# Fetches of turned squares moved from SyncE's queue to GpSimd's, and two first weight loads put in sequence, in a transformer kernel on 8 cores

### Which function is being tuned?

```python
def layer(x, context, ...):            # x: (64, 128, 128), context: (64, 77, 96)
    x = attention(layer_norm(x, g1, b1), layer_norm(x, g1, b1), Wq1, Wk1, Wv1, Wo1, bo1) + x
    x = attention(layer_norm(x, g2, b2), context, Wq2, Wk2, Wv2, Wo2, bo2) + x
    h, gate = split(layer_norm(x, g3, b3) @ W1 + b1f)       # 2 x 512
    return h * gelu(gate) @ W2 + b2f + x

def attention(x, ctx, Wq, Wk, Wv, Wo, bo):                  # 16 heads of 64
    q, k, v = heads(x @ Wq), heads(ctx @ Wk), heads(ctx @ Wv)
    return merge(softmax(q @ k.T * 64 ** -0.5) @ v) @ Wo + bo
```

### What was edited?

Two things. The second half of the first layer's query and key weights is loaded by SyncE right behind the first half, ahead of the other loads, instead of by ScalarE. And the fetch of unit 1 of each batch is issued by GpSimd, in the step after that of its turning, behind the normalization of that step, instead of by SyncE right behind the store. The fetch of unit 0 stays where it was.

```diff
@@ block.sync
             load_x(0)
             load_raw(0, 0, 0)
+            load_raw(0, 0, 1)
             load_x(1)
             load_wv(0, 0)
             load_x(2)
@@ block.sync, in each step
                     store_squares(*unit)
                     if q:
                         fetch_squares(L, n, b, q - 1)
-                    if q == BY_SQUARES[n] - 1:
-                        fetch_squares(L, n, b, q)
@@ block.gpsimd
+            def fetch_squares(L, n, b, q):
+
+                squares, j_rows, ab = PHASES[n].squares, PHASES[n].J, att_batch(L, n, b)
+                pool.wait_ge(stored[q], 16 * stores(q, ab))
+                if ab:
+                    pool.wait_ge(pv, 2 * (ab - 1) + q // 2 + 1)
+                for j in range(squares):
+                    rows = min(SQUARE, (j_rows - j * SQUARE + 15) // 16 * 16)
+                    pool.dma_start(pt_sq[j * SQUARE:j * SQUARE + rows, q * SQUARES:(q + 1) * SQUARES],
+                                 turns[q * P:(q + 1) * P, j].rearrange("(i c) x -> c i x", c=SQUARE)[0:rows]).then_inc(moved[q], 16)
+
             for S in STEPS:
                 unit = unit_at(S - EXP_LAG)
                 if unit:
@@ block.gpsimd, behind the normalization of the step
+                unit = unit_at(S - SQUARES_LAG - 1)
+                if unit and unit[3] == 1:
+                    fetch_squares(*unit[:4])
@@ block.scalar
             act.dma_start(par_sb[:], par).then_inc(par_in, 16)
-            cols = CHUNKS // 2 * (P + SELF.E)
-            act.dma_start(raw[:, cols:2 * cols], wqk[0][0, 1]).then_inc(raw_in[1], 16)
```

### What did one profiled run look like?

One profiled execution on the slowest core, in us unless ns is written; L12 is line 12 of the kernel. 1 busy time (PEld: TensorE's weight loads), 2 busy tenths in 40 slices (PEclk: granted clock), 3 DMA queues, 4 the chain that ended last, 5 costly groups with the idle time before them and its releaser, 6 DMA issues.

```text
span 419.0 us, 10582 instructions; the slowest of 8 cores (413.7 to 419.0 us)
## 1 busy us (share of the span) xinstructions
PE 409.9 (98%) x3446; PEld 370.1 (88%) x3446; DVE 327.7 (78%) x812; ACT 316.6 (76%) x1311; POOL 171.2 (41%) x220
## 2 busy tenths in 40 slices
PE   7999999999999999999999999999999999999997
PEld 6979898988899999888988899898889999888897
DVE  2499989798877977875679987888987798787654
ACT  1389787878878888787367978797887889878722
POOL 2524664345232456542103547443533234635220
PEclk9599999999999999999999999999999999999999
DMA  7914323323333333343120423321333222223201
GB/s 193 265 68 141 100 77 103 95 72 97 95 119 96 96 109 108 109 120 109 52 88 2 150 91 102 103 78 50 104 106 121 72 70 87 75 92 97 69 2 52
DMA packets 46822, 40.13 MB, mean 96 GB/s; under 512 B 6256, under 2 KB 41072, under 8 KB 46768
## 3 DMA queue, kind: packets, MB, share of 16 engines
q1 hardware_dynamic: 46480, 38.92, 30.6%
q10 hardware_dynamic: 288, 0.54, 0.5%
HBM read 24.24 MB, written 15.20 MB: 94 GB/s over the span
## 4 chain that ended last, share of the span: by engine, by line
PE 85%; DVE 6%; POOL 3%; ACT 2%; issue 2%; DMA 2%; SPq 0%; DVEq 0%; POOLq 0%
PE ot_ps L794 13%; PE ot_ps L806 12%; PE it_ps L632 10%; PE it_ps L634 9%; PE it_ps L633 9%; PE sc_ps L632 7%; PE sc_ps L633 6%; PE sc_ps L634 6%; PE tr_ps L769 6%; DMA raw<-in_wqk 2%; PE it_ps L652 2%; PE tr_ps L821 2%; PE ot_ps L821 1%; PE it_ps L692 1%; DVE w_lo L967 1%
## 5 line engine op out<-in xcount | busy, mean ns | idle before, releaser
L619 POOL TENSOR_TENSOR probs<-probs,rrec 128x308 f32<-128x308 f32 (+1 forms) x128 | 111.5, 872 | 187.6 <-DVE rrec L1090 185.7
L914 ACT ACTIVATE probs<-sc_ps,nmax 128x128 f32<-128x128 f32 (+1 forms) x512 | 170.8, 355 | 10.2 <-DVE nmax L1059 9.9
L914 ACT ACTIVATION_READ_ACCUMULATOR probs<-sc_ps,nmax 128x1 f32 x512 | 109.4, 214 | 0.0
L967 DVE TENSOR_TENSOR w_lo<-it_ps,w_hi 128x312 fp32r<-128x312 f32 (+1 forms) x128 | 73.1, 577 | 22.2 <-ACT w_hi L888 21.8
L888 ACT CAST w_hi<-it_ps 128x312 fp32r<-128x312 f32 (+1 forms) x128 | 64.7, 508 | 30.5 <-PE it_ps L634 26.7
L1059 DVE TENSOR_REDUCE nmax<-sc_ps 128x4 f32<-128x308 f32 (+1 forms) x128 | 73.2, 572 | 4.6 <-PE sc_ps L634 4.1
L806 PE MATMUL ot_ps<-wo_sb,ot 128*128 128x128 f32 x512 | 64.7, 275 | 0.0
L806 PEld LDWEIGHTS ot_ps<-wo_sb,ot 128*128 128x128 f32 x512 | 62.6, 191 | 2.2
L794 PE MATMUL ot_ps<-pt_sq,v_sb 128*64 128x128 f32 (+1 forms) x1024 | 63.0, 276 | 0.0
L794 PEld LDWEIGHTS ot_ps<-pt_sq,v_sb 128*64 128x64 f32 (+1 forms) x1024 | 55.2, 137 | 5.8 <-issue 4.1
L632 PE MATMUL sc_ps<-w_hi,xt_hi 128*128 128x312 f32 (+1 forms) x128 | 51.6, 403 | 0.0
(11 more groups left out here) (98 smaller groups left out, 747.2 us busy)
## 6 DMA issues: line engine op xcount, KB each, us to landing
pt_sq<-turns SPq DMA_DIRECT2D x192, 64.0 KB, 2.0
turns<-sq SPq DMA_DIRECT2D x32, 256.0 KB, 2.1
turns<-sq SPq DMA_DIRECT2D x32, 192.0 KB, 1.9
wo_sb<-in_wo SPq DMA_DIRECT2D x4, 512.0 KB, 6.9
raw<-in_wqk SPq DMA_DIRECT2D x8, 224.0 KB, 5.3
raw<-in_w SPq DMA_DIRECT2D x8, 128.0 KB, 2.4
pt_sq<-turns SPq DMA_DIRECT2D x32, 32.0 KB, 2.0
raw<-in_wqk SPq DMA_DIRECT2D x8, 128.0 KB, 2.6
```

The source lines that it names most:

```text
L619: nc.gpsimd.tensor_tensor(pr, pr, rrec[:, k % PRING, :].unsqueeze(2).to_broadcast([P, HG, J]), ALU.mult).then_inc(probs_normed, 1)
L914: ins = nc.scalar.activation(probs[:, k % PRING, t, 0:ph.J], sc_ps[k % 2][:, t * ph.JP:t * ph.JP + ph.J], ACT.Exp, bias=nmax[:, k % PRING, ...
L967: nc.vector.tensor_tensor(w_lo[:, w_slot(g), cols], src[:, 0:ph.HI * ph.GJ], w_hi[:, w_slot(g), cols].bitcast(F32), ALU.subtract).then_inc ...
```

### What were the times without the change?

| | |
|---|---|
| time, median of 3 runs | 422.13 us (422.05 to 422.46) |
| profiled execution: its own time / span of slowest core | 420.79 us / 419.0 us |
| spans of cores 0 to 7 | 414.8, 413.7, 415.8, 416.5, 416.1, 416.5, 413.8, 419.0 us |
| mean granted clock of TensorE | 1.000, but core 6 0.999 and core 7 0.988 |
| core 7, granted clock 7 to 10 / 10 to 14 / 14 to 20 us | 0.92 / 0.50 / 0.52 |
| busy on core 7: TensorE, its weight loads | 409.9 us (98%), 370.1 us (88%) |
| VectorE, ScalarE, GpSimd | 327.7 us (78%), 316.6 us (76%), 171.2 us (41%) |
| SyncE, one issue of a fetch (L503): least, median, most | 302, 429, 1895 ns |
| a fetch, from issue to landing, median | 2.0 us |
| values of the batch that is fetched about 57 us are weighed from | 64.12 us |

### What was predicted before the run?

TensorE was taken to bound the kernel nearly everywhere, busy 409.9 of 419.0 us. The sum was 422.1 - 1.3 (gap) - 1.0 (clock) + 0.3 (steps with splits) = 420.1 us, range 416.8 to 428.5.

### What happened to the run time?

Run time went up by 3.5%.

The changed kernel takes 436.95 us (median of 4 runs, 436.13 to 438.30), against 422.09 us before: 14.9 us more, a ratio of 1.0353 (95% interval 1.0331 to 1.0375). That is slower, and outside the predicted range. Its profiled execution took 436.96 us and has spans of 428.2 to 435.1 us; all eight cores are longer than they were.

What follows compares the result with a forecast made beforehand.

Steps and rivals of the forecast that it cites:

- The fetch fits where no split falls: GpSimd between normalizations, from 58.4 to 60.54 us: four issues at SyncE's 429 ns take 1.7 us and fit without a split.
- the steps with splits cost 0.3 us in all: GpSimd's steps where a split of 1.9 us also falls: an allowance of 0.3 us added to the kernel time.
- the 2.00 us of idling: GpSimd's idle time ahead of the normalization at 57.35 us, cited as room for the fetch issues.
- The price of an issue: GpSimd's time per fetch issue, taken as SyncE's 429 ns; 112 issues in all, four or three per batch.
- The rival: GpSimd's issues at about 1 us delay normalization, VectorE and TensorE, 0.25 us per batch: 428 us; slower had 0.39.
- Moving the fetches buys nothing directly: TensorE shows no wait for fetched squares, whose SyncE fetches land after 2.0 us; no direct gain.
- The start gains 1.3 us for the gap and 1.0 us for the clock: Kernel start: sequential weight halves remove TensorE's 1.43 us idling, and core 7's half clock from 10 us may stay away.

### Why was the prediction wrong?

**The cause.** The forecast was 420.1 us, and 436.95 us was measured. The changed kernel is 14.9 us slower because GpSimd's issues of the fetches take its time in order, ahead of work that others wait for. 112 issues hold it for 61.7 us, and VectorE's wait for normalized probabilities rose from 2.7 to 17.7 us on core 1. With the fetches left on SyncE and GpSimd made to clear a scratch tile for the same 61.4 us at the same points, the kernel took 434.7 us against 420.8: 14 us, without GpSimd moving any data. "Room" is the time from the normalization ahead of the fetch to the next one in the kernel before, less GpSimd's other work in it; "hold" is what the issues take. Holding GpSimd only in the 14 of 32 places with less than 1.2 us of room kept 10.9 us of that. TensorE's clock adds to it: only two of 32 cores, in four runs, kept a mean granted clock of 0.999 or more, and these took 428.5 and 431.7 us; the three cores at 0.980 or 0.984 took 435.1 to 436.5 us.

**The fetch fits where no split falls, and the steps with splits cost 0.3 us in all.** This is the step that failed. One place was read and taken for all, and at that place the wrong gap: the 2.00 us of idling stand ahead of the normalization in front of the fetch. Between that one and the next GpSimd has a split of 1.9 us and idled 0.23 us, so the room was 0.25 us, and the normalization slipped by 1.93 us on core 1. The price of an issue was the smaller error: 429 ns was assumed, from SyncE, and 556 ns on average was measured, 2.2 us for four. With 429 ns the overruns would still sum to about 16 us (an estimate from the room of each place), where 0.3 us was allowed. The room varies from 0 to 2.8 us between batches, and is below 1.2 us in seven of the sixteen batches of a layer. There the next normalization slips by the hold less the room, 1.1 to 1.95 us; where the room is 2.1 us or more it slips by 0.1 us at most, the last batch of a layer apart. Over the two layers of core 1 the overruns sum to 23.9 us by the gaps of the trace before, and a good part is caught up by the next units: with GpSimd only held, at the same places, the delay against the kernel before grew by 11.5 us from core 1's first normalization to its last. In the three batches of the first layer with a split behind the fetch the slips are 1.93, 1.63 and 1.59 us, 5.2 us together.

**The rival: if an issue costs about 1 us, the normalization comes 1.9 us late and the time is 428 us.** Its chain was right: a late normalization, then VectorE's turning, then TensorE. Its condition was not needed: it left out the split that stands between the fetch and that normalization, and with the split 556 ns are enough for the same 1.9 us. Its price of 0.25 us in each of 32 batches (8 us) was too low: the holds alone cost 14 us, 0.44 us per batch.

**What the prediction did not have.** GpSimd also makes the deviations for the next rows. At the end of each layer the fetch stands ahead of them. On core 2 the time between the two layers' normalizations grew from 34.1 to 35.5 us, and that from the last normalization to the end from 24.4 to 25.8 us; with GpSimd held at the seven places of little room alone it was 34.0 and 24.6 us. So each layer end costs some 1.4 us. At 170 us on core 1 the chain of waits runs through fetch, splits, normalization and deviation before TensorE gets its rows (start, duration, what):

```profile
167.60 0.53 POOL pt_sq L619 x2
168.13 0.51 issue
168.64 0.51 POOL pt_sq L619
169.15 0.63 POOL wv_hi L607
169.78 0.07 issue
169.85 1.28 POOL wv_lo L609
171.14 0.66 POOL probs L629
...
172.16 1.04 POOL rstd L576
...
174.13 0.60 DVE xn L1059 x2
...
174.87 1.09 PE it_ps L705 x4
```

**Moving the fetches buys nothing directly.** Right: TensorE waited at most 2.9 us for squares on any core before. It also costs a second, smaller sum. With the fetches on GpSimd and the old start the kernel took 438.7 us, 4 us more than with the clears alone (3.3 us by the ratios to the kernel before), and TensorE waited 3.7 to 6.4 us for fetched squares, by core, against 0 to 3.2. The late place alone is not it: issued by SyncE one step later the kernel took 421.8 against 420.8 us, no measurable difference. Late place and late GpSimd together fit these 4 us, but that is not shown: no run separates them from what the queue itself may add. The landing does not tell the two queues apart: 2.2 us, median, from GpSimd, and 2.2 us for the like fetches that SyncE still issues in the changed kernel (2.0 to 2.1 in the kernel before). The Trainium skill, "DMA: Bandwidth & Descriptors", section "Anatomy of one DMA — SWDGE (gpsimd) path", puts most of a fixed 2 us into the completion and calls descriptor generation small; the landing agrees, while 512 to 750 ns of GpSimd per issue was not small here.

**The start gains 1.3 us for the gap and 1.0 us for the clock.** That the drop of the clock may stay away with the gap closed was right. The sum of 2.3 us came out near by luck: with the two weight halves in sequence and nothing else changed, the kernel took 418.8 us against 420.8, ratio 0.9964 (0.9933 to 0.9995). Of its two terms the gap was worth almost nothing by itself. The wait of TensorE for the first half went (0 to 1.4 us, by core), but cores with a mean granted clock of 0.999 or more took 414.5 us on average, against 414.6 in the kernel before. TensorE waits for normed rows instead: 2.1 to 3.0 us on five of eight cores, where seven of eight had waited at most 1.6. These rows come behind the addition of biases on GpSimd, which starts at 15.3 us on average over the cores with either order. In the changed kernel it starts at 16.0, and on core 3 GpSimd waited 2.54 us for the biases where it had waited 0.83 us. So nearly all of the 2 us is the clock, which was put at 1.0: with the halves in sequence no core was below 0.992 in 10 runs, while 13 of 18 runs of the kernel before had a core at 0.984 to 0.988.

The two parts make up the whole: ratios of 1.0397 for the fetches and 0.9964 for the start multiply to 1.036, and the whole change measured 1.0353.

### What carries over to other kernels?

Moving an issue to an engine that is 41% busy is not free: price it as work in that engine's order, at each place, as hold less room, where room is the idle time to the next thing that somebody waits for, all its other work in the gap taken off. That gives the slip at each place, not yet the loss: here the overruns summed to 23.9 us, and a like hold cost 14. A mean idle share or one typical gap says nothing about the places where splits, statistics or shorter steps fall together. And look at everything that stands behind the inserted work, not only at the instruction next in kind.

### What did the hardware show?

- A DMA issued by GpSimd shows as busy time of GpSimd, 548 ns median (512 to 750), for 64 KB mostly, and its packets on a queue of their own; SyncE took 424 ns median for the like in the same kernel. The Trainium skill, "Trainium Kernel Development and Optimization", section "Key Constraints", says that issuing from several engines only saves the sequencer's issue time; here it moved that time ahead of work that other engines wait for.
- TensorE's clock fell to half (1.2 GHz) behind waits of TensorE, but not behind every one. With the weight halves in sequence core 5 idled 1.96 us until 19.02 us and had a granted clock of 0.65 from 20 to 24 us; core 2 of the kernel before idled 1.96 us until 19.15 us and kept 1.00. On core 1 of the changed kernel it was busy 1.13 of the 2 us from 174 on and the granted clock was 0.52, then 0.50 to 180 us; it had waited 1.64 us for the rows at 174.87. At the start cores 3, 4 and 7 stood at 0.57 to 0.60 from 20 to 24 us. Core 7 had waited 2.65 us for normed rows at 19.71:

```profile
19.71 0.62 PE L705 MATMUL it_ps<-ident,xn 128*128 128x128 f32 x2 [2.65 <-DVE xn L1059]
```

- The kernel before comes in two times, by that clock at the start: runs whose lowest core had a mean granted clock of 0.999 or more took 417.2 to 418.5 us, those with a core at 0.984 to 0.988 took 420.3 to 424.0 us. In the profiled execution of the kernel before, core 7 alone fell, to 0.50 to 0.52 from 10 to 20 us, and was 2.5 us longer than the next core. With the two halves in sequence no core was below 0.992, in 10 runs.
